# Layer-0 attention: score chunks and turned maxima share three PSUM banks by turns

**Profile.** One profiled execution on the slowest core, in us unless ns is written; L12 is line 12 of the kernel. 1 busy time (PEld: TensorE's weight loads), 2 busy tenths in 40 slices (PEclk: granted clock), 3 DMA queues, 4 the chain that ended last, 5 costly groups with the idle time before them and its releaser, 6 DMA issues.

```text
span 2906.9 us, 50196 instructions
## 1 busy us (share of the span) xinstructions
PE 2525.4 (87%) x17636; PEld 1887.2 (65%) x17636; DVE 2001.6 (69%) x6442; ACT 1576.8 (54%) x2853; POOL 802.9 (28%) x891
## 2 busy tenths in 40 slices
PE   4988499999999543449999999999999999999998
PEld 2444143343343243337888888999999999999997
DVE  3222477777777338968888987776767676767675
ACT  1444277777777412225656556555555555555553
POOL 3666345521211156411111111111111111111111
PEclk9899699999999876669999999999999999999999
DMA  2444455543333264341121131101110102010100
GB/s 83 136 138 142 139 165 190 187 151 118 110 106 92 59 225 152 129 155 36 39 70 52 43 117 34 39 23 39 66 39 23 39 23 83 23 39 23 39 12 10
DMA packets 137540, 246.16 MB, mean 85 GB/s; under 512 B 23504, under 2 KB 96720, under 8 KB 132176
## 3 DMA queue, kind: packets, MB, share of 16 engines
q1 hardware_dynamic: 123344, 215.18, 22.7%
q0 software_dynamic: 13952, 27.82, 3.1%
HBM read 158.42 MB, written 84.49 MB: 84 GB/s over the span
## 4 chain that ended last, share of the span: by engine, by line
PE 45%; DVE 7%; ACT 2%; issue 2%; DMA 0%; SPq 0%; POOL 0%; DVEq 0%; POOLq 0%
PE ps L1441 10%; PE ps L1534 7%; PE ps L1517 6%; PE ps L1505 6%; PE ps L1427 5%; PE ps L1494 4%; PE ps L1476 2%; PE ps L1463 2%; PE ps L1524 2%; PE ps L1485 2%; DVE m_delta L1769 1%; DVE m_mem L1778 1%; ACT m_eq L1617 0%; DVE m_sk L1724 0%; DVE m_rowmax L1733 0%
## 5 line engine op out<-in xcount | busy, mean ns | idle before, releaser
L786 DVE CUSTOM_DVE_ANT_0 a_masked<-ps,a_behind 128x128 bf16<-128x128 f32 (+3 forms) x1024 | 446.6, 487 | 139.3 <-PE ps L672 137.6
L1441 PE MATMUL ps<-m_xT,m_wqk 128*128 128x512 f32 x1536 | 421.6, 410 | 12.6 <-DVE m_own L1943 10.9
L758 ACT ACTIVATE a_p<-ps 128x1024 f32<-128x1024 f32 (+2 forms) x384 | 338.2, 882 | 149.3 <-PE ps L697 147.6
L1393 POOL TENSOR_TENSOR m_pr<-m_near,m_prec 128x512 f32<-128x512 f32 x128 | 133.6, 1044 | 805.8 <-DVE m_prec L1743 805.8
L1645 ACT ACTIVATE m_am<-ps,m_rd 64x128 f32<-64x128 f32 x896 | 263.1, 356 | 91.1 <-DVE m_rd L1764 88.5
L1441 PEld LDWEIGHTS ps<-m_xT,m_wqk 128*128 128x128 f32 x1536 | 271.4, 190 | 59.6 <-DVE m_own L1943 11.2
L672 PE MATMUL ps<-a_k,a_q 96*128 96x128 bf16 (+3 forms) x1024 | 232.7, 309 | 85.3 <-DVE a_rowmax L786 46.7
L1517 PEld LDWEIGHTS ps<-m_delta,m_kn 128*128 128x128 f32 x1792 | 236.1, 191 | 41.0 <-DVE m_delta L1769 12.6
L1517 PE MATMUL ps<-m_delta,m_kn 128*128 128x129 f32 x1792 | 241.8, 277 | 16.8 <-ACT m_am L1645 12.9
L1778 DVE TENSOR_TENSOR m_mem<-m_mem,ps 128x258 f32<-128x258 f32 x448 | 184.0, 422 | 97.2 <-PE ps L1517 91.3
L1505 PE MATMUL ps<-m_mem,m_sg 128*128 128x129 f32 x1792 | 239.8, 276 | 12.6 <-DVE m_mem L1778 12.4
(11 more groups left out here) (248 smaller groups left out, 4684.7 us busy)
## 6 DMA issues: line engine op xcount, KB each, us to landing
m_xT<-xt_dram SPq DMA_DIRECT2D x32, 1024.0 KB, 5.3
parts<-p_part SPq DMA_DIRECT2D x192, 128.0 KB
a_q<-parts SPq DMA_DIRECT2D x64, 192.0 KB
a_k<-parts SPq DMA_DIRECT2D x64, 192.0 KB
values<-p_v SPq DMA_DIRECT2D x16, 544.0 KB, 4.7
a_v<-values SPq DMA_DIRECT2D x64, 136.0 KB
outs<-a_o POOLq DMA_DIRECT2D x256, 34.0 KB
a_q<-parts SPq DMA_DIRECT2D x64, 128.0 KB
```

The costliest lines, as they stand in the source:

```text
L758: nc.scalar.activation(pt[u % 2][:, h0:h0 + n, START[k]:START[k + 1]], src, ACT.Exp, scale=float(HD) ** -0.5).then_inc(exp_done, 1)
L786: last = nc.vector.tensor_tensor_reduce(masked[:, to:to + wide], ps[:, 4 + at % 2, h * wide:(h + 1) * wide], behind[:, S - wide:S], 1.0, - ...
L1441: last = nc.tensor.matmul(ps[:, bank, :], weights, x, start=(c == 0 and n == 0), stop=(c == KC - 1 and n == 2))
```

**Timings so far.**

| what | before |
|---|---|
| median of 3 runs | 2912.8 us (2912.08 to 2913.37) |
| profiled execution, time / span | 2908.67 us / 2906.9 us |
| PE / DVE / ACT / POOL busy over the span | 87% / 69% / 54% / 28% |
| first and last start of a score matmul (L672) | 339.0 us / 971.1 us |
| 700 to 800 us: PE / DVE / ACT busy | about 92.5 / 77 / 77 us |
| granted PE clock, 460 to 960 us | 1.00 |

**Reference program.**

```python
xn = layernorm(x)                                   # x: 8 batches x 512 tokens x 256
# two causal attentions of 16 heads with head size 16 read xn (attn and ffn)
scores = einsum('bqhd,bkhd->bhqk', q, k) / sqrt(16)
scores = where(causal, scores, -1e9)
out = einsum('bhqk,bkhd->bqhd', softmax(scores), v)
x = x + (out_attn @ w_o) * silu(out_ffn @ Wp)
# then layer 1: a segment-wise delta-rule attention and a spline FFN (not touched)
...
```

**Modification.** The eleven score chunks and the one transposition of the maxima of each turn now go through banks 4, 5 and 7 in rotation, in TensorE's program order. The waits ahead of a score chunk follow the rotation: a chunk waits for VectorE to have read the chunk three uses back, and where the use three back is the turned maxima (chunk 4 of a unit from u = 2 on, chunk 2 of unit 1) it waits for ScalarE's copy of them, `m_placed`. The program order of every engine is as before.

```diff
+        S_BANKS = (4, 5, 7)
+        def s_bank(u, c):
+            at = 12 * u + c if u < 2 else 12 * u - 1 + c + (c > MAX_AT)
+            return S_BANKS[at % 3]
-        def mt(lo, hi):
-            return ps[STACK:STACK + MROWS, 7, lo // 2:hi // 2].bitcast(BF16)
+        def mt(u, lo, hi):
+            at = 11 if u == 0 else 12 * u + 13
+            return ps[STACK:STACK + MROWS, S_BANKS[at % 3], lo // 2:hi // 2].bitcast(BF16)
+        def bank_free(pe, u, c):
+            at = u * N_S + c
+            if (u == 1 and c == 2) or (u >= 2 and c == 4):
+                pe.wait_ge(m_placed, u)
+            elif (u == 1 and c < 2) or (u >= 2 and c in (2, 3)):
+                pe.wait_ge(s_taken, at - 1)
+            elif at >= 3:
+                pe.wait_ge(s_taken, at - 2)
...
             def score(u, c):
...
-                if at >= 2:
-                    pe.wait_ge(s_taken, at - 1)
-                bank, wide = 4 + at % 2, (k + 1) * P
+                bank_free(pe, u, c)
+                bank, wide = s_bank(u, c), (k + 1) * P
```

More of the change, by code:

```diff
@@ L664, in score @@
             def score(u, c):
-                slot, (k, h0, n), at = u % NSLOT, S_CHUNKS[c], u * N_S + c
+                slot, (k, h0, n) = u % NSLOT, S_CHUNKS[c]
                 if c == 0:
                     pe.wait_ge(loaded[slot], (u // NSLOT + 1) * (16 * N_LOAD))
-                if at >= 2:
-                    pe.wait_ge(s_taken, at - 1)
-                bank, wide = 4 + at % 2, (k + 1) * P
+                bank_free(pe, u, c)
+                bank, wide = s_bank(u, c), (k + 1) * P
                 for h in range(n):
@@ L678, in turn_max @@
                 for k in range(NBLK):
-                    last = nc.tensor.transpose(mt(k * P, (k + 1) * P), mp[:, k * GH:(k + 1) * GH, :].rearrange("p h m -> p (h m)"),
+                    last = nc.tensor.transpose(mt(u, k * P, (k + 1) * P), mp[:, k * GH:(k + 1) * GH, :].rearrange("p h m -> p (h m)"),
                                                w["ident_b"][:, :])
@@ L737, in copy_max @@
                 act.wait_ge(mt_ready, u + 1)
-                nc.scalar.activation(qs[u % NSLOT][STACK:STACK + MROWS, :, :], mt(0, S).unsqueeze(1).broadcast_to([MROWS, GH, S]),
+                nc.scalar.activation(qs[u % NSLOT][STACK:STACK + MROWS, :, :], mt(u, 0, S).unsqueeze(1).broadcast_to([MROWS, GH, S]),
                                      ACT.Copy).then_inc(m_placed, 1)
@@ L785, in _ @@
                         to = GH * P * k * (k + 1) // 2 + (h0 + h) * wide
-                        last = nc.vector.tensor_tensor_reduce(masked[:, to:to + wide], ps[:, 4 + at % 2, h * wide:(h + 1) * wide], behind[:, S - wide:S],
+                        last = nc.vector.tensor_tensor_reduce(masked[:, to:to + wide], ps[:, s_bank(u, c), h * wide:(h + 1) * wide], behind[:, S - wide:S],
                                                               1.0, -BIG, ALU.add, ALU.max, accum_out=rowmax[:, k * GH + h0 + h:k * GH + h0 + h + 1])
```

**Forecast.** The prediction took TensorE to set the pace in the attention stage; 2912.8 us plus 62 waits of 1.9 us (118 us) gave 3031 us. Less a few microseconds for the first units, it forecast 3028 us, range 3008 to 3045.

**Effect.** Run time went up by 6.1%.

The changed kernel takes 3089.72 us (median of 4 runs, 3085.67 to 3093.65) where the kernel before takes 2912.83 us (median of 4 runs): a ratio of 1.0607, with a 95% interval of 1.0589 to 1.0626. It is 177 us slower. The profiled execution took 3085.67 us, with a span of 3083.7 us.

The account below looks back on a forecast made before the run.

Parts of the forecast that it names:

- That TensorE sets the pace and that its 0.72 us of waits at chunks 2 and 3 stay: Attention stage: TensorE runs one unit every 9.94 us; its waits of 0.43 and 0.29 us get no slack.
- That chunk 4 moves to the end of the copy, 1.9 us later: Chunk 4, in the turned maxima's bank, waits for ScalarE's copy: from 757.72 to about 759.6, 1.9 us later.
- That nothing gives the wait back, and the unit becomes 11.85 us: From chunk 4 to the next copy: a closed chain without slack, so the unit becomes about 11.85 us.
- The sum: Whole kernel: 62 units with the new 1.9 us wait add 118 us to 2912.8 us, giving 3031 us.
- The range of 3008 to 3045 us: Whole kernel: bounds set around the predicted 3028 us; slower by over 0.2% was given 0.95.
- The way to the other side: Attention stage: copy off the path, extra bank removes 0.72 us x 62 = 45 us, giving 2868 us; faster given 0.03.

**Why the prediction was right in its direction and wrong in its size.**

The main cause, outright: chunk 4 of the eleven score chunks of each unit (one pass of the attention loop) now writes into the bank that holds the turned maxima, so TensorE stands still for 1.81 us until ScalarE has copied them out, and in 38 of 60 units its clock then falls from 2.4 to 1.2 GHz for about 3.4 us. The wait makes the unit 11.82 us long instead of 9.94 us, the wait and the fallen clock together 13.39 us, and the kernel is 177 us slower. Of the 179 us that the attention stage grew by in the traces, 113 are the wait, 60 the clock, and 7 lie at its two ends (rounded).

- **That TensorE sets the pace and that its 0.72 us of waits at chunks 2 and 3 stay.** Right. They were 0.43 and 0.29 us and are 0.44 and 0.30 us. The turned maxima come between chunks 1 and 2 in the rotation, so a third bank gives these two nothing.
- **That chunk 4 moves to the end of the copy, 1.9 us later.** Right. The copy began as chunk 4 used to be issued. It now ends at 747.14 and chunk 4 starts at 747.19. With the two banks of before and only this wait added, the kernel took 3123.31 us, so the wait makes the loss without any rotation.
- **That nothing gives the wait back, and the unit becomes 11.85 us.** Right for the chain: 11.82 us in each unit whose clock stayed full. The shorter stall at chunks 0 and 1 is real (they take 0.60 us for 0.79) but does not shorten the unit: with the same two waits at chunk 4, the kernel with three banks took 3120.23 us and the one with two banks 3123.31 us.
- **The sum, "62 x 1.9 = 118 us, so 3031 us", and the predicted 3028 us.** Here it failed. The sum took the time of TensorE's work as fixed and so put one term at nothing, without a reason: what a gap in every unit does to the clock. Before, the granted clock was 1.00 from 460 to 960 us and the longest wait of a matmul in the window read was 0.4 us; with gaps of 1.81 us it was 0.91 over 500 to 1000 us. In the long units TensorE is busy 10.70 us for 9.16 us, with the same work on VectorE and ScalarE. The missing term is 38 x 1.57 = 60 us. With the gap filled by matmuls that compute nothing of use, and the wait kept, the kernel took 3028.31 us and every unit 11.82 us. That is the sum without the term; the 61 us above it are the clock's.
- **The range of 3008 to 3045 us** had room only for an error in the wait. With the 1.57 us measured afterwards, a clock that falls in all units would give some 118 + 62 x 1.57 = 215 us, or 3128 us, and the range should have allowed for such a case.
- **The way to the other side,** that the copy is not on the path and the third bank gains 45 us by removing TensorE's waits on VectorE, did not come about. The waits stayed, and the wait for the copy came on top. With ScalarE's copy moved ahead of one exponential the rotation took 2926.05 us, still 1.0041 times the kernel before.

On the clock the Trainium skill, in "TensorE: Matmul & The Clock Gate", section "HAM oscillation — how this bites in real kernels", says that a wait which comes back in every pass of a loop can throw the array to its half clock again and again, and puts the loss at the time spent there times one half. The waits of its example, for DMA, last some 3 to 5 us; here waits of 1.81 us were followed by the half clock in 38 of 60 units, and the measurement decides. By the page's one half an estimate for 3.4 us at the low clock is 1.7 us; the traces have 1.57 us a unit, which is near it and decides.

The clock's term changes much with a small change of the gap. With one more, always fulfilled, wait ahead of chunk 4 the gap grew from 1.81 to 1.90 us and the clock fell in 53 units instead of 38. The kernel took 3120.23 us, 31 us more, of which 15 x 1.57 = 24 us are the clock's. The longer gap also made each unit 0.08 us longer, and no run tells these two apart as the reason for the 15 further falls.

Why a gap of the same 1.81 us is followed by a full clock in one unit and a half clock in the next was not tried and stays open. It is not chance from unit to unit: in the trace of the changed kernel, from the sixteenth distance between copies on, the same order of four long units, a short, a long and two short ones comes again and again up to the stage's end.

**What to carry to other kernels.**

Before buffers are pooled, look up for each of them who frees it and when: a rotation is as slow as its slowest reader, and one late reader (here a copy of 1.87 us that stands behind an exponential in ScalarE's order) stops a producer that used to run past it. When a forecast puts a gap of more than a microsecond into every turn of a TensorE loop, price the clock as well as the wait, with one bound at the full clock and one at the half. If such a pooling is wanted, move the late reader forward first: here that took the loss from 177 to 13 us. It did not make the pooling a gain.

**What the runs showed of the hardware that was not expected.**

- Gaps of 1.81 us, one in each 12 to 13 us, were followed by a granted clock of 0.50 in 38 of 60 units. The clock fell not in the gap but after the matmuls had begun again, 0.88 us behind it in one unit read and about 1.6 us in another, and stayed low for about 3.4 us. With the gap filled by matmuls it did not fall.
- With 0.09 us more of gap (1.90 for 1.81 us) the clock fell in 53 units instead of 38, and the kernel took 31 us more.
- A second wait, long fulfilled, ahead of the one that counts took 0.1 us: the matmul started 0.15 us behind the end of the copy and not 0.05 us.
- Eight added matmuls of 512 columns a unit, 1.89 us of work for nothing, made the changed kernel 61 us faster.
